# Scores of the first query tile by one 256-column product and a VectorE addition, with that tile taken last

## The chip, the cores and the metric

The kernel runs on one core of one Trainium2 chip. The metric is device time in microseconds (us) of one execution. TensorE (PE in the profile) multiplies matrices into PSUM, VectorE (DVE) and ScalarE (ACT) read PSUM and work element by element, GpSimd (POOL) works on SBUF alone, and SyncE (SP) issues the transfers (DMA).

## What is computed

One transformer block with adaptive layer norm: x is (8, 512, 256) in float32, 16 attention heads of 128, then a routed feed-forward part. The part that matters here is attention, for each of 8 batches and 16 heads:

```
q = jnp.einsum('bsd,hed->bhse', x, W_Q)
k = jnp.einsum('bsd,hed->bhse', x, W_K)
v = jnp.einsum('bsd,hed->bhse', x, W_V)
scores = jnp.einsum('bhse,bhme->bhsm', q, k) * scale
scores = jnp.where(causal, jnp.float32(-1000000000.0), scores)
pattern = jax.nn.softmax(scores, axis=-1)
z = jnp.einsum('bhsm,bhme->bhse', pattern, v)
out = jnp.einsum('bhse,hde->bsd', z, W_O)
```

## The kernel before

The program handles 8 x 16 = 128 heads one after the other; one head is one `step(i, h, b, n, ...)` on each engine, with i from 0 to 127 and h = i mod 16. Every operand of a large product is kept as two float32r parts, hi and lo (the rounded number and what rounding left over), and a product is three matmuls, hi by hi, lo moving, lo stationary (`split_product`, the list `PASSES`, one helper whose line L1156 all of them carry). Each of the three is called a pass here.

The 512 queries of a head are cut into four tiles t of 128. Because of the causal mask, tile t needs only 128 * (t + 1) keys. `scores` takes the tiles in `S_ORDER` = 3, 2, 0, 1, that is 512, 384, 128 and 256 columns. Tile 3 goes to PSUM bank 0, tile 2 to bank 1, tile 0 to the last 128 columns of bank 1, tile 1 to bank 2.

After `scores(i)`, TensorE computes q and k of the next head (`queries_keys`, 12 passes of 512 columns), the output projection of head i - 3 (`project`, 12 passes of 256 columns), and the weighted values of head i - 2 (`weighted_values`, 12 passes). In every odd head it then computes v for two heads at once (`values`, 24 passes of 256 columns), into banks 1 and 2. ScalarE rounds each of these banks to `v_hi` (L672) and VectorE takes the rest to `v_lo` (L965, semaphore `v_split`). So in the even head that follows, the scores may enter bank 1 only after the first `v_lo`, and bank 2 only after the second:

```
if t in (2, 1):
    if h % 2 == 0 and not (first and h == 0):
        pe.wait_ge(v_split, before if t == 2 else i)
```

A wait stands in TensorE's single queue, so all that comes behind it waits too. VectorE reads the scores of a tile with the mask added and the row extreme taken (L918), ScalarE takes the exponential (L645), VectorE the inverse of the sums (L940), GpSimd multiplies by it (L500), VectorE turns the blocks (L894), and SP writes the blocks to DRAM and reads them back in another order (`p_dram`, `pt_lo`), two heads ahead of the weighted values that need them.

Of the kernel before, what the change touches and what calls it, by code (L numbers as in the profile page):

```python
# [19 lines left out]
ALU = mybir.AluOpType  # L20
# [3 lines left out]
F32R = mybir.dt.float32r  # L24

P = 128
# [6 lines left out]
PASSES = ((0, 0), (0, 1), (1, 0))  # L33


S_ORDER = (3, 2, 0, 1)
S_DONE = (1, 2, 2, 3)
S_BANK = {3: 0, 2: 1, 1: 2, 0: 1}
S_COL = {3: 0, 2: 0, 1: 0, 0: 3 * P}
V_BANK = (1, 2)  # L40
QK_BANK = (3, 4)
Z_BANK = 5
# [4 lines left out]

J_ORDER = (0, 1, 3, 2)
J_SLOT = {0: 0, 1: 4, 3: 7, 2: 8}
T_PIECES = ((3, 0, 3), (3, 3, 1), (2, 0, 3), (0, 0, 1), (1, 0, 2))  # L50


def tile_at(i):

    return P * (i * (i + 1) // 2)
# [7 lines left out]
def alone(eng, semaphore, value):  # L63

    eng.wait_ge(semaphore, value)
    eng.nop(nofuse=True)
# [7 lines left out]
def both_layers(nc, shared, x, wqk_d, wv_d, wo_d, c_d, wmod_d, up_d, down_d, small, small_loads, x1, p_dram, out):  # L74


    psum, stage, mod_t, gates, ident, xin, ht32, hts, xres, y, up_loaded, small_loaded, y_free = shared
    wg, bg, b_gate, b_up, b_sup, b_raw = small
    B, SEQ, D = x.shape
# [51 lines left out]
    with ExitStack() as ctx:  # L131
        def sb(name, shape, dt=F32):
            return ctx.enter_context(nc.sbuf_tensor(name, shape, dt))

        def sem(name):
            return ctx.enter_context(nc.semaphore(name))

        def pair_of(name, shape):
            return [sb(name + "_hi", shape, F32R), sb(name + "_lo", shape, F32R)]
# [11 lines left out]
        minus_half = sb("minus_half", [P, NT])  # L151

        qt = pair_of("qt", [P, SEQ])
        kt = pair_of("kt", [P, SEQ])
        v = pair_of("v", [P, NT, 2 * P])
        probs = sb("probs", [P, SW])
        blocks = sb("blocks", [P, QUADS, SLOTS, Q])
# [27 lines left out]
        mask = sb("mask", [P, SEQ])  # L185
# [41 lines left out]
        v_split = sem("v_split")  # L227
        s_psum = sem("s_psum")
        s_masked = sem("s_masked")
        p_exp = sem("p_exp")  # L230
        sum_inv = sem("sum_inv")
        p_norm = sem("p_norm")
# [120 lines left out]
        def _(sp):  # L353
# [12 lines left out]
            def step(i, h, b, n, before, first=False, last=False):  # L366
                two = h % 2
                if last and h == WEIGHTS_AT:
                    weights_to_dram(0)
                sp.wait_ge(blocks_turned, i * len(T_PIECES) + len(T_PIECES))  # L370
                if not first or h >= 2:
# [45 lines left out]
            def weights_to_dram(b):  # L417
                sp.wait_ge(w_rows_ready, b * 2 + 2)
                sp.dma_start(w_dram[b], w_rows[W_RAW:W_RAW + NE, :]).then_inc(w_stored, DMA_INC)
# [38 lines left out]
        def _(pool):  # L458
# [37 lines left out]
            def step(i, h, b, n, before, first=False, last=False):  # L496
                alone(pool, sum_inv, i + 1)
                for t in S_ORDER:
                    row = probs[:, tile_at(t):tile_at(t + 1)]
# [92 lines left out]
        def _(act):  # L592
# [48 lines left out]
            def step(i, h, b, n, before, first=False, last=False):  # L641
                for k, t in enumerate(S_ORDER):
                    act.wait_ge(s_masked, i * NT + k + 1)
# [173 lines left out]
        def _(dve):  # L817
# [21 lines left out]
            def ht_rest(b, n, c):  # L839

                alone(dve, ht_hi, b + 1)
                dve.tensor_tensor(hts[n][1][:, c, :], ht32[:, c, :], hts[n][0][:, c, :],
                                  ALU.subtract).then_inc(ht_split, 1)
# [44 lines left out]
            def turn_blocks(i, t, j, count):  # L888


                dve.wait_ge(p_norm, i * NT + S_ORDER.index(t) + 1)
                at = tile_at(t) + j * P
# [19 lines left out]
            def step(i, h, b, n, before, first=False, last=False):  # L912
                if not first or h >= 1:
                    alone(dve, blocks_turned, i * len(T_PIECES))
                for k, t in enumerate(S_ORDER):
                    alone(dve, s_psum, i * 3 + S_DONE[k])
                    width = P * (t + 1)
                    dve.tensor_tensor_reduce(  # L918
                        out=probs[:, tile_at(t):tile_at(t + 1)],
                        in0=psum[:, S_BANK[t], S_COL[t]:S_COL[t] + width], in1=mask[:, SEQ - width:],  # L920
                        scale=1.0, scalar=HUGE, op0=ALU.add, op1=ALU.min,
                        accum_out=neg_max[:, t:t + 1]).then_inc(s_masked, 1)

                if h in MEASURE_TILES:
                    layer_norm_statistics(b + 1, MEASURE_TILES[h])
                if h in CENTER_TILES:
                    layer_norm_apply(b + 1, CENTER_TILES[h])
                if h in REST_CHUNK:
                    ht_rest(b + 1, 1 - n, REST_CHUNK[h])
                if last and h == GATE_WEIGHTS_AT:  # L930
                    gate_weights_split()
                if last and h == SECOND_MEASURE_AT:
                    second_statistics(1)
                if last and h in SECOND_CENTER:
                    second_apply(1, SECOND_CENTER[h])
                if last and h == WEIGHTS_AT:
                    dve.wait_ge(f_consts, 5)
                    weights(0)
                dve.wait_ge(p_exp, i * NT + NT)
                dve.reciprocal(inv_sum[:], row_sum[:]).then_inc(sum_inv, 1)  # L940
                more = not last or h < H - 1
                if more:
                    qk_lo(i + 1, 0)
                if not first or h >= 1:
                    dve.wait_ge(blocks_stored, i * DMA_INC)
                for k, piece in enumerate(T_PIECES):
                    turn_blocks(i, *piece)
                    if k == 1 and more:
                        qk_lo(i + 1, 1)
                if last and h == LOGITS_AT:  # L950
                    logits_read(0, V_BANK[0])
                if not first or h >= 2:
                    z_lo(i - 2)
                if last and h == LOGITS_AT:
                    dve.wait_ge(f_consts, 5)
                    logits_turned_read(0, V_BANK[1])
                    ranks(0)
                if h == GATE_AT and not first:
                    gate_output(b - 1, b * H)
                if h % 2:  # L960
                    for half in range(2):
                        dve.wait_ge(v_hi, i + half)
                        out = v[1][:, 2 * half:2 * half + 2, :].rearrange("p t n -> p (t n)")
                        hi = v[0][:, 2 * half:2 * half + 2, :].rearrange("p t n -> p (t n)")
                        dve.tensor_tensor(out, psum[:, V_BANK[half], :], hi, ALU.subtract).then_inc(v_split, 1)  # L965
                if first and h == 0:
                    weights_lo(dve, 0, wv_hi, wv_flat, wv_split)
# [184 lines left out]
        def _(pe):  # L1152
            def split_product(out, stationary, moving, start, stop, skip=False):

                for n, (s, m) in enumerate(PASSES):
                    last = pe.matmul(out, stationary(s), moving(m), start=start and n == 0,  # L1156
                                     stop=stop and n == len(PASSES) - 1, skip_group_check=skip)
                return last
# [38 lines left out]
            for k in range(2):  # L1197
                for c in range(DC):
                    last = pe.matmul(psum[0:B, 2, k * D:(k + 1) * D], act_c[:, c, :],
                                     wmod[:, c, (3 * k + 2) * D:(3 * k + 3) * D],  # L1200
                                     start=(c == 0), stop=(c == DC - 1))
# [17 lines left out]
            def scores(i, h, b, before, first, last):  # L1219
                pe.wait_ge(qk_split, i * 2 + 2)  # L1220
                if not first or h >= 1:
                    pe.wait_ge(s_masked, i * NT)
                for t in S_ORDER:
# [3 lines that stand above are left out]
                        if h == TURN_AT + 1:  # L1227
                            pe.wait_ge(ht32_ready, b * DC + DC + (1 if t == 2 else 2))
                        if first and h - 1 in GATES_AT:
                            pe.wait_ge(gate_copied, 2 * GATES_AT.index(h - 1) + (1 if t == 2 else 2))  # L1230
                        if last and h == LOGITS_AT + 1:
                            if t == 2:
                                pe.wait_ge(logit_t_ready, 1)
                            else:
                                pe.wait_ge(logit_read, 1)
                        if last and h == WEIGHTS_AT + 1 and t == 2:
                            pe.wait_ge(w_rows_ready, 2)
                    width = P * (t + 1)
                    done = split_product(psum[:, S_BANK[t], S_COL[t]:S_COL[t] + width],
                                         lambda s: qt[s][:, t * P:(t + 1) * P], lambda m: kt[m][:, 0:width],  # L1240
                                         True, True)
                    if t != 2:
                        done.then_inc(s_psum, 1)

            def weighted_values(i, odd):
# [295 lines left out]
```

## Time and profile before

| | us |
|---|---|
| median of 3 runs | 1547.59 (1545.78 to 1547.67) |
| profiled execution, its time | 1552.31 |
| profiled execution, its span | 1550.3 |
| TensorE busy in the span | 1517.4 (98%), 9432 matmuls |
| VectorE busy | 1035.1 (67%) |
| ScalarE busy | 901.6 (58%) |
| GpSimd busy | 1038.9 (67%) |
| mean granted TensorE clock | 0.995 of 2.4 GHz |

The span runs from the first to the last instruction. The ends of matmuls in the profile are modelled and overlap the next matmul, so what a pass costs is read from one start to the next.

### The profile page before, as it was taken

The page shows a single profiled execution, that of the slowest core. Times are in us where ns is not written, and L with a number is a line of the kernel's source. Part 1 is how long each engine was busy: PE and PEld are TensorE (multiplying, and loading weights), DVE is VectorE, ACT ScalarE, POOL GpSimd, SP SyncE. Part 2 cuts the span into 40 slices and gives each one's busy share as a digit, 9 for nine tenths or more (in the row PEclk, how much of TensorE's full clock was granted, in tenths as well). Part 3 has the DMA queues.
Part 4 walks back from the last instruction along what each step waited for, and adds up shares of the span by engine and source line. Part 5 has one row for each costly group of instructions (what it writes and reads, how often), then busy time and mean ns, then how long its engine had stood idle before and what let it go on. Part 6 is the DMA issues. An engine that isn't in the chain of part 4 may idle for free.

```text
span 1550.3 us, 27516 instructions
## 1 busy us (share of the span) xinstructions
PE 1517.4 (98%) x9432; PEld 1367.2 (88%) x9432; DVE 1035.1 (67%) x2860; ACT 901.6 (58%) x1914; POOL 1038.9 (67%) x1014
## 2 busy tenths in 40 slices
PE   7899999999999999999999999999999989999998
PEld 5789989999998999998999999999999878888887
DVE  5676676767666767675767666766676876656543
ACT  4676556656665666565655656665656664544442
POOL 3897777677777777776777777777778773434332
PEclk9999999999999999999999999999999999999999
DMA  6554545445544454445444544454455442232231
GB/s 252 164 162 137 183 150 171 135 146 152 164 136 140 152 173 138 137 150 163 133 141 150 164 136 137 152 170 146 136 151 178 145 157 82 95 97 82 83 109 41
DMA packets 172430, 220.58 MB, mean 142 GB/s; under 512 B 12331, under 2 KB 168019, under 8 KB 171907
## 3 DMA queue, kind: packets, MB, share of 16 engines
q1 hardware_dynamic: 172290, 218.84, 44.9%
q8 instruction: 74, 1.21, 0.3%
q14 instruction: 66, 0.53, 0.1%
HBM read 126.42 MB, written 92.37 MB: 141 GB/s over the span
## 4 chain that ended last, share of the span: by engine, by line
PE 86%; DMA 4%; DVE 4%; ACT 3%; issue 1%; SPq 1%; POOL 0%; POOLq 0%; DVEq 0%
PE psum L1156 83%; DMA p_dram<-blocks 2%; DMA pt_lo<-p_dram 2%; ACT probs L645 1%; DVE blocks L894 1%; SPq L382 1%; ACT pt_hi L620 1%; PE psum L1165 1%; PE psum L1323 1%; DVE kt_lo L849 0%; DMA stage<-in_wo 0%; DVE qt_lo L849 0%; PE psum L1317 0%; DVE z_lo L900 0%; ACT qt_hi L615 0%
## 5 line engine op out<-in xcount | busy, mean ns | idle before, releaser
L500 POOL TENSOR_SCALAR probs<-probs,inv_sum 128x512 f32<-128x512 f32 (+3 forms) x512 | 262.9, 533 | 267.3 <-DVE inv_sum L940 267.3
L487 POOL TENSOR_TENSOR pt_lo<-pt_lo,pt_hi 128x1280 fp32r<-128x1280 f32 x128 | 378.5, 2957 | 29.3 <-ACT pt_hi L620 28.6
L645 ACT ACTIVATE probs<-probs,neg_max 128x512 f32<-128x512 f32 (+3 forms) x512 | 281.8, 552 | 176.9 <-DVE neg_max L918 176.9
L620 ACT ACTIVATE pt_hi<-pt_lo 128x1280 fp32r<-128x1280 f32 x128 | 163.1, 1274 | 152.1 <-DMA pt_lo<-p_dram 151.7
L894 DVE STREAM_TRANSPOSE blocks<-probs 128x384 f32<-128x384 f32 (+2 forms) x640 | 236.6, 416 | 9.2 <-POOL probs L500 8.4
L918 DVE CUSTOM_DVE_ANT_0 probs<-psum,mask 128x512 f32<-128x512 f32 (+3 forms) x512 | 220.7, 485 | 6.9 <-PE psum L1156 6.2
L1156 PE MATMUL psum<-ht_hi,ws_hi 128*128 128x512 f32 x512 | 202.6, 396 | 0.0
L1156 PE MATMUL psum<-ht_lo,ws_hi 128*128 128x512 f32 x512 | 202.2, 395 | 0.0
L1156 PE MATMUL psum<-ht_hi,ws_lo 128*128 128x512 f32 x512 | 202.1, 395 | 0.0
L900 DVE TENSOR_TENSOR z_lo<-psum,z_hi 128x512 fp32r<-128x512 f32 x128 | 88.4, 691 | 161.2 <-ACT z_hi L626 161.0
L1156 PE MATMUL psum<-kt_hi,qt_hi 128*128 128x512 f32 (+3 forms) x512 | 171.0, 334 | 14.2 <-DVE v_lo L965 7.2
L481 POOL TENSOR_TENSOR ws_lo<-wqk,ws_hi 128x512 fp32r<-128x512 f32 x128 | 165.0, 1289 | 19.5 <-POOL ws_hi L479 3.6
L1156 PE MATMUL psum<-pt_lo,v_hi 128*128 128x512 f32 (+3 forms) x512 | 166.0, 324 | 0.0
L1156 PE MATMUL psum<-pt_hi,v_lo 128*128 128x512 f32 (+3 forms) x512 | 165.7, 324 | 0.0
L1156 PE MATMUL psum<-kt_lo,qt_hi 128*128 128x512 f32 (+3 forms) x512 | 165.7, 324 | 0.0
L1156 PE MATMUL psum<-kt_hi,qt_lo 128*128 128x512 f32 (+3 forms) x512 | 165.5, 323 | 0.0
L1156 PE MATMUL psum<-pt_hi,v_hi 128*128 128x512 f32 (+3 forms) x512 | 165.5, 323 | 0.0
L1156 PE MATMUL psum<-wo_hi,z_hi 128*128 128x256 f32 x512 | 144.4, 282 | 3.9 <-DVE z_lo L900 3.9
L1156 PE MATMUL psum<-wo_lo,z_hi 128*128 128x256 f32 x512 | 143.7, 281 | 0.0
L1156 PE MATMUL psum<-wo_hi,z_lo 128*128 128x256 f32 x512 | 143.5, 280 | 0.0
L1156 PE MATMUL psum<-wv_hi,ht_hi 128*128 128x256 f32 x512 | 141.8, 277 | 0.0
L1156 PE MATMUL psum<-wv_lo,ht_hi 128*128 128x256 f32 x512 | 141.3, 276 | 0.0
(189 smaller groups left out, 3859.6 us busy)
## 6 DMA issues: line engine op xcount, KB each, us to landing
p_dram<-blocks SPq DMA_DIRECT2D x128, 640.0 KB, 3.1
pt_lo<-p_dram SPq DMA_DIRECT2D x512, 160.0 KB, 3.1
wqk<-w_dram SPq DMA_DIRECT2D x8, 768.0 KB, 5.0
stage<-w_dram SPq DMA_DIRECT2D x8, 768.0 KB, 5.1
xin<-in_x SPq DMA_DIRECT2D x8, 512.0 KB, 4.7
xres<-in_x SPq DMA_DIRECT2D x8, 512.0 KB, 5.3
x_dram<-y SPq DMA_DIRECT2D x8, 512.0 KB, 4.3
xin<-x_dram SPq DMA_DIRECT2D x8, 512.0 KB, 4.4
```

Source lines behind the costliest of these rows:

```text
L382: sp.dma_start(pt_lo[two][c * Q:(c + 1) * Q].bitcast(F32).rearrange("p r s q -> p r (s q)"), p_dram[two, c].rearrange("(r i) n -> i r n", ...
L481: pool.tensor_tensor(ws[1][:], src, ws[0][:], ALU.subtract).then_inc(w_staged, 1)
L487: pool.tensor_tensor(flat[1], flat[1].bitcast(F32), flat[0], ALU.subtract).then_inc(pt_split, 1)
L500: pool.tensor_scalar(row, row, inv_sum[:, t:t + 1], 1.0, ALU.mult, ALU.mult).then_inc(p_norm, 1)
L620: act.activation(pt_hi[h % 2][:].rearrange("p r s q -> p (r s q)"), pt_lo[h % 2][:].bitcast(F32).rearrange("p r s q -> p (r s q)"), ACT.Copy)\
L645: act.activation(row, row, ACT.Exp, bias=neg_max[:, t:t + 1], scale=-1.0, accum_out=row_sum[:, t:t + 1]).then_inc(p_exp, 1)
L894: dve.transpose(blocks[:, :, first:first + 3 * (count - 1) + 1:3, :].rearrange("p c j q -> p j c q"), probs[:, at:at + count * P].rearrang ...
L900: dve.tensor_tensor(z[1][:], psum[:, Z_BANK, :], z[0][:], ALU.subtract).then_inc(z_split, 1)
L918: dve.tensor_tensor_reduce(out=probs[:, tile_at(t):tile_at(t + 1)], in0=psum[:, S_BANK[t], S_COL[t]:S_COL[t] + width], in1=mask[:, SEQ - w ...
L1156: last = pe.matmul(out, stationary(s), moving(m), start=start and n == 0, stop=stop and n == len(PASSES) - 1, skip_group_check=skip)
L1165: last = pe.transpose(psum[:, banks[c], t * P:(t + 1) * P], xin[:, t, c * P:(c + 1) * P], ident[:])
L1323: last = pe.matmul(psum[:, bank, :], wg2[:, c, :], hts[b % 2][m][:, c, :], start=c == 0 and m == 0, stop=c == DC - 1 and m == 1)
```

## The change

Tile order becomes 3, 2, 1, 0. Tile 0 moves from bank 1 into columns 256 to 511 of bank 2, behind tile 1. The two parts of k now lie in one buffer, so that one moving operand of 256 columns holds the first 128 keys of k_hi and of k_lo. For tile 0 one pass multiplies q_hi by both and writes two neighbouring blocks of 128 columns; a second pass of 128 columns adds q_lo by k_hi to the first block. VectorE then adds the second block and the mask into `probs` (a new instruction, with a semaphore `s_cross` of its own) and uses that sum where the mask stood.

```
-S_ORDER = (3, 2, 0, 1)
-S_DONE = (1, 2, 2, 3)
-S_BANK = {3: 0, 2: 1, 1: 2, 0: 1}
-S_COL = {3: 0, 2: 0, 1: 0, 0: 3 * P}
+S_ORDER = (3, 2, 1, 0)
+S_DONE = (1, 2, 3, 3)
+S_BANK = {3: 0, 2: 1, 1: 2, 0: 2}
+S_COL = {3: 0, 2: 0, 1: 0, 0: 2 * P}
...
-T_PIECES = ((3, 0, 3), (3, 3, 1), (2, 0, 3), (0, 0, 1), (1, 0, 2))
+T_PIECES = ((3, 0, 3), (3, 3, 1), (2, 0, 3), (1, 0, 2), (0, 0, 1))
...
-        kt = pair_of("kt", [P, SEQ])
+        kt_both = sb("kt", [P, 2, SEQ], F32R)
+        kt = [kt_both[:, part, :] for part in range(2)]
...
+                    addend = mask[:, SEQ - width:]
+                    if t == 1:
+                        dve.tensor_tensor(probs[:, tile_at(0):tile_at(1)], psum[:, S_BANK[0], S_COL[0] + P:S_COL[0] + 2 * P],
+                                          mask[:, SEQ - P:], ALU.add).then_inc(s_cross, 1)
+                    if t == 0:
+                        alone(dve, s_cross, i + 1)
+                        addend = probs[:, tile_at(0):tile_at(1)]
                     dve.tensor_tensor_reduce(
                         out=probs[:, tile_at(t):tile_at(t + 1)],
-                        in0=psum[:, S_BANK[t], S_COL[t]:S_COL[t] + width], in1=mask[:, SEQ - width:],
+                        in0=psum[:, S_BANK[t], S_COL[t]:S_COL[t] + width], in1=addend,
...
-                    done = split_product(psum[:, S_BANK[t], S_COL[t]:S_COL[t] + width],
-                                         lambda s: qt[s][:, t * P:(t + 1) * P], lambda m: kt[m][:, 0:width],
-                                         True, True)
-                    if t != 2:
+                    out = psum[:, S_BANK[t], S_COL[t]:S_COL[t] + width]
+                    if t == 0:
+                        pe.matmul(psum[:, S_BANK[0], S_COL[0]:S_COL[0] + 2 * P], qt[0][:, 0:P], kt_both[:, :, 0:P],
+                                  start=False, stop=False, skip_group_check=True)
+                        done = pe.matmul(out, qt[1][:, 0:P], kt[0][:, 0:P], start=False, stop=True, skip_group_check=True)
+                    else:
+                        done = split_product(out, lambda s: qt[s][:, t * P:(t + 1) * P], lambda m: kt[m][:, 0:width],
+                                             True, t != 1, skip=t == 1)
+                    if t != 1:
                         done.then_inc(s_psum, 1)
```

TensorE's queue before, in the scores of the even head 2 (out<-moving,stationary, then the output's size, then the semaphores waited for):

```order
L1156 MATMUL psum<-kt_hi,qt_hi 128x384 [waits v_split]
L1156 MATMUL psum<-kt_lo,qt_hi 128x384
L1156 MATMUL psum<-kt_hi,qt_lo 128x384
L1156 MATMUL psum<-kt_hi,qt_hi 128x128
L1156 MATMUL psum<-kt_lo,qt_hi 128x128
L1156 MATMUL psum<-kt_hi,qt_lo 128x128
L1156 MATMUL psum<-kt_hi,qt_hi 128x256 [waits v_split]
L1156 MATMUL psum<-kt_lo,qt_hi 128x256
L1156 MATMUL psum<-kt_hi,qt_lo 128x256
L1156 MATMUL psum<-ht_hi,ws_hi 128x512 [waits w_staged]
```

The same place of TensorE's queue in the changed kernel, where the helper's line is L1165 and both parts of k are called `kt`:

```order
L1165 MATMUL psum<-kt,qt_hi 128x384 [waits v_split]
L1165 MATMUL psum<-kt,qt_hi 128x384
L1165 MATMUL psum<-kt,qt_lo 128x384
L1165 MATMUL psum<-kt,qt_hi 128x256 [waits v_split]
L1165 MATMUL psum<-kt,qt_hi 128x256
L1165 MATMUL psum<-kt,qt_lo 128x256
L1250 MATMUL psum<-kt,qt_hi 128x256
L1252 MATMUL psum<-kt,qt_lo 128x128
L1165 MATMUL psum<-ht_hi,ws_hi 128x512 [waits w_staged]
```

The second wait for `v_split` has moved: three passes stood between the 384-column passes and that wait, now none does, and the passes of tile 0 (two in place of three) stand behind it.

VectorE's queue before, in the same head, from the second and last `v_lo` to the inverse of the sums (the rows without inputs fetch the row extreme of the row above):

```order
L965 TENSOR_TENSOR v_lo<-psum,v_hi 128x512 [waits v_hi] x2
L918 ISA probs,neg_max<-psum,mask 128x512 [waits blocks_turned,s_psum]
L918 ISA neg_max 128x1
L918 ISA probs,neg_max<-psum,mask 128x384 [waits s_psum]
L918 ISA neg_max 128x1
L918 ISA probs,neg_max<-psum,mask 128x128 [waits s_psum]
L918 ISA neg_max 128x1
L918 ISA probs,neg_max<-psum,mask 128x256 [waits s_psum]
L918 ISA neg_max 128x1
L940 RECIPROCAL inv_sum<-row_sum 128x4 [waits p_exp]
```

The same place in the changed kernel:

```order
L974 TENSOR_TENSOR v_lo<-psum,v_hi 128x512 [waits v_hi] x2
L927 ISA probs,neg_max<-psum,mask 128x512 [waits blocks_turned,s_psum]
L927 ISA neg_max 128x1
L927 ISA probs,neg_max<-psum,mask 128x384 [waits s_psum]
L927 ISA neg_max 128x1
L922 TENSOR_TENSOR probs<-psum,mask 128x128 [waits s_psum]
L927 ISA probs,neg_max<-psum,mask 128x256
L927 ISA neg_max 128x1
L927 ISA probs,neg_max<-psum,probs 128x128 [waits s_psum,s_cross]
L927 ISA neg_max 128x1
L949 RECIPROCAL inv_sum<-row_sum 128x4 [waits p_exp]
```

The new addition (L922) stands third and now waits for the last pass of tile 0; the 256-column tile keeps its place after it, and the 128-column tile comes last.

## Rows read from the trace of the kernel before

**Rows 1.** The page: busy time by engine, and the chain that ended last.

```profile
PE 1517.4 (98%) x9432; PEld 1367.2 (88%) x9432; DVE 1035.1 (67%) x2860; ACT 901.6 (58%) x1914; POOL 1038.9 (67%) x1014
...
PE 86%; DMA 4%; DVE 4%; ACT 3%; issue 1%; SPq 1%; POOL 0%; POOLq 0%; DVEq 0%
```

**Rows 2.** Timeline of odd head 71: start, length (us), engine, line, operation, out<-in.

```profile
709.39 0.22 PE L1156 MATMUL psum<-kt_hi,qt_hi 128*128 128x128 f32 x1
...
709.67 0.34 PE L1156 MATMUL psum<-kt_hi,qt_hi 128*128 128x256 f32 x1
...
710.08 0.40 PE L1156 MATMUL psum<-ht_hi,ws_hi 128*128 128x512 f32 x1
```

**Rows 3.** The same timeline: twelve projection passes, first and end; 128-column passes.

```profile
712.85 0.28 PE L1156 MATMUL psum<-wo_hi,z_hi 128*128 128x256 f32 x1
...
714.27 0.40 PE L1156 MATMUL psum<-pt_hi,v_hi 128*128 128x512 f32 x1
...
715.57 0.27 PE L1156 MATMUL psum<-pt_lo,v_hi 128*128 128x128 f32 x1
...
715.79 0.34 PE L1156 MATMUL psum<-pt_hi,v_hi 128*128 128x256 f32 x1
```

**Rows 4.** Timeline around the scores of even head 78, all engines.

```profile
780.00 0.28 PE L1156 MATMUL psum<-wv_hi,ht_lo 128*128 128x256 f32 x1
...
780.32 0.60 ACT L672 ACTIVATE v_hi<-psum 128x512 fp32r<-128x512 f32 x1 [0.76 <-PE psum L1156]
...
780.95 0.69 DVE L965 TENSOR_TENSOR v_lo<-psum,v_hi 128x512 fp32r<-128x512 f32 x1 [0.67 <-ACT v_hi L672]
...
781.34 0.22 PE L1156 MATMUL psum<-kt_hi,qt_hi 128*128 128x128 f32 x1
...
781.69 0.38 PE L1156 MATMUL psum<-kt_hi,qt_hi 128*128 128x256 f32 x1
...
782.15 0.39 PE L1156 MATMUL psum<-ht_hi,ws_hi 128*128 128x512 f32 x1
```

**Rows 5.** Timeline: second v_lo and first 256-column pass, even head 4.

```profile
67.92 0.69 DVE L965 TENSOR_TENSOR v_lo<-psum,v_hi 128x512 fp32r<-128x512 f32 x1 [0.67 <-ACT v_hi L672]
...
68.67 0.38 PE L1156 MATMUL psum<-kt_hi,qt_hi 128*128 128x256 f32 x1
```

**Rows 6.** The same two rows in even head 124.

```profile
1219.58 0.69 DVE L965 TENSOR_TENSOR v_lo<-psum,v_hi 128x512 fp32r<-128x512 f32 x1 [0.67 <-ACT v_hi L672]
...
1220.32 0.38 PE L1156 MATMUL psum<-kt_hi,qt_hi 128*128 128x256 f32 x1
```

**Rows 7.** Groups of VectorE by shape: busy us, mean ns of one, idle before.

```profile
L900 DVE TENSOR_TENSOR z_lo<-psum,z_hi 128x512 fp32r<-128x512 f32 x128 | 88.4, 691 | 161.2 <-ACT z_hi L626 161.0
...
L918 DVE CUSTOM_DVE_ANT_0 probs<-psum,mask 128x128 f32<-128x128 f32 x128 | 36.6, 286 | 0.0
```

**Rows 8.** Timeline of VectorE, head 77: last tile's row extreme, inverse of sums.

```profile
772.57 0.08 DVE L918 DVE_READ_ACCUMULATOR2_ANT neg_max<- 128x1 f32 x1
773.84 0.18 DVE L940 RECIPROCAL inv_sum<-row_sum 128x4 f32<-128x4 f32 x1 [1.19 <-ACT probs L645]
```

**Rows 9.** Timeline of ScalarE in the same head: exponentials of 128 and 256 columns.

```profile
772.83 0.39 ACT L645 ACTIVATE probs<-probs,neg_max 128x128 f32<-128x128 f32 x1
...
773.22 0.49 ACT L645 ACTIVATE probs<-probs,neg_max 128x256 f32<-128x256 f32 x1
```

**Rows 10.** Waits: who waited for whom, us in total, times, longest.

```profile
PE psum L1156 <- DVE v_lo L965: 7.2, 7, 2.0
```

**Rows 11.** The chain that ended last, in order of time, around the stalled head 72.

```profile
702.17 2.29 ACT probs L645 x8
...
708.02 5.31 DMA p_dram<-blocks
...
721.00 0.61 DVE v_lo L965
...
721.65 5.81 PE psum L1156 x21
```

More of the change, by code:

```diff
@@ L229, in both_layers @@
         s_masked = sem("s_masked")
+        s_cross = sem("s_cross")
         p_exp = sem("p_exp")
```

## Prediction

> **What bounds the kernel now.** I read the page first. TensorE is busy 98% of the span and the chain that ended last lies on it for 86% [rows 1]; no other engine comes near. So a change pays or costs by what it does to the distance between one TensorE pass and the next, and work on other engines counts only where TensorE waits for it.
>
> Next I read the timeline of a head in which nothing waits. In odd head 71 the first pass of tile 0 starts at 709.39, the first of tile 1 at 709.67, and the next product (the first of `queries_keys`) at 710.08 [rows 2]. Tile 0 and tile 1, six passes, take 0.69 us. Two prices come from the same timeline: twelve passes of 256 columns go from 712.85 to 714.27, 0.118 us each, and two passes of 128 columns from 715.57 to 715.79, 0.11 us each [rows 3]. A pass of 128 columns is hardly cheaper than one of 256. That is where the change finds its gain: it trades three short passes for one long and one short.
>
> Then I looked at a head in which a wait stands, the even head 78 [rows 4]. Read its rows as one chain. The last pass of `values` starts at 780.00; ScalarE, which had sat idle for TensorE, rounds the second bank at 780.32; VectorE, idle for ScalarE, takes the rest at 780.95 and ends at 781.64; TensorE's first pass of tile 1 starts at 781.69, which is 0.05 later. Nothing in that chain has slack: each link waited for the one before, back to TensorE's own last pass of `values`. Meanwhile TensorE did tiles 3 and 2 and, from 781.34, tile 0. From the start of tile 0 to the start of tile 1 it took 0.35 us, against 0.28 in the odd head: so tile 0 nearly fills the time until bank 2 comes free. From the release at 781.69 to the next product at 782.15 the three passes of tile 1 take 0.46, since the first also has its weights to load. Tile 0 and 1 together take 0.81 there.
>
> The same holds from head 4 [rows 5] to head 124 [rows 6]: in each the first pass of tile 1 starts 0.05 to 0.06 after the second `v_lo` ends. Of the 64 even heads I count 55, these two the first and the last, in which bank 2 comes free only after tile 0 has begun, so that tile 1 would have to wait if it stood in the place of tile 0. The other 9 were held up before that, in tile 3 or 2, or have no v ahead of them.
>
> **The change part by part.** *Odd heads, and the 9 even ones.* Removed: three 128-column passes. Added: one of 256 and one of 128. Tiles 1 and 0 are then four passes of 256 and one of 128: 4 x 0.118 + 0.11 = 0.58, against 0.69. Gain 0.11 us in each of 128 - 55 = 73 heads, 7.9 us.
>
> *The 55 even heads.* Tile 1 now follows tile 2 at once, so TensorE reaches the wait for `v_split` at the place where tile 0 began, 781.34 in head 78, and stands there until 781.69, because the release is set by the end of `values` and not by the scores. Then come the three passes of tile 1 in 0.46, and only then tile 0 in 0.118 + 0.11. Together 0.35 + 0.46 + 0.23 = 1.04, against 0.81: a loss of 0.23 us in each, 12.5 us in all. The work of tile 0 that used to fill the wait now stands behind it. Everything else of TensorE is queued behind these passes and starts later by as much.
>
> *Sum of the two:* 12.5 - 7.9 = +4.6 us.
>
> *What gives some of it back.* In a few even heads TensorE is held at tile 2 by the first `v_lo`: 7 such waits, 7.2 us together, the longest 2.0 [rows 10]. Around head 72 the chain that ended last shows why: exponentials at 702.17, the store of the blocks from 708.02 for 5.31 us, the load after it, and so on to `v_lo` at 721.00 and TensorE at 721.65 [rows 11]. That chain starts from a `v_lo` and does not pass through the scores of tiles 0 and 1, so a TensorE that arrives 0.23 - 0.11 = 0.12 later only waits 0.12 less: 7 x 0.12 = 0.8 us back. Net +3.8 us.
>
> *Price of the last pass.* No row shows a 128-column pass followed by one of 512 columns. By the row for two 128-column passes it is 0.11; by halving a 256-column pass it would be 0.06 [rows 3]. I take 0.11, as its neighbours in the rows are 128-column passes themselves, each with a weight load in front. With 0.06 each head would be 0.05 better. The Trainium skill, "TensorE: Matmul & The Clock Gate", section "Back-to-back issue gap", gives N / 2.4 + 2.5 ns for an isolated warm matmul, some 56 ns at 128 columns; the trace's 0.11 disagrees with that for a stream in which each pass loads weights of its own, and by the page's figure the sum would come out below zero, near the second rival.
>
> *Price of the two-part moving operand.* A pass over 2 x 128 columns at two places of `kt` is not in the trace. It costs between one 256-column pass (0.12) and two of 128 (0.22) [rows 3]. I take 0.12: the moving operands of the weighted values already come in pieces of 32 columns, and their 128-column passes are those of 0.11 above.
>
> *VectorE.* Added per head: one addition of 128 columns from PSUM and a wait for its own result. The nearest rows are the 128-column reduction from PSUM, 286 ns, and the 512-column two-input operation from PSUM, 691 ns [rows 7]; I take 0.29, as the width is the first one's. What covers it is ScalarE. In head 77 VectorE has the last row extreme at 772.65 and then sits idle 1.19 us for ScalarE before the inverse [rows 8]; ScalarE begins the last tile only at 773.22 [rows 9], 0.57 later. With the 128-column tile last, ScalarE would reach it 0.10 later still (0.49 for the 256-column exponential in place of 0.39 for the other), and its extreme would be there at 772.94. Even at 691 ns the addition would be late by 0.02. The wait for `s_cross` lies behind the 256-column reduction and costs nothing. So I cost all of it at zero; without that cover the inverse of the sums, GpSimd's multiplication, the blocks and the store of that head would each be 0.3 late, which TensorE meets two heads later and feels only where a stall like that of head 72 stands.
>
> **The rivals.** *The wait does not bind* (the other side): if bank 2 came free 0.35 us earlier than now, all 128 heads would gain 0.11, -13.8 us, 1533.8. It decides from a release before 781.34 in a head like 78. Against it: ScalarE waited 0.76 for TensorE and VectorE 0.67 for ScalarE ahead of that release [rows 4], and nothing in the change moves `values` against the scores.
>
> *The last pass is cheap*, 0.06: the loss in the 55 is 0.18, the gain in the 73 is 0.16, net -1.7, with the give-back -2.5 us: 1545.1. For it speaks only that no row shows that neighbour; against it the 0.11 of the rows.
>
> *VectorE's addition reaches the stalls*: 7 x 0.3 = 2.1 us on top, 1553.5. For it: the stalled chain does pass through VectorE's and ScalarE's work on the scores [rows 11]; against it the 0.57 of cover.
>
> *The two-part operand costs two passes*: 0.33 lost in the 55, nothing gained in the 73, +17 us, 1565.
>
> **How the numbers follow.** The profiled execution took 1552.31 us, so the sum gives 1556.1 for one like it; it lies 4.7 above the median of the runs shown, 1547.59, and what is added does not depend on that, so I forecast 1547.6 + 3.8 = 1551.4 us. About 0.2%, 3.1 us, is what a measurement can tell here, and the forecast is barely over it.
>
> Chances: the forecast case 0.63 (its own range 1549 to 1553.5, above 1550.7 in six of ten), the cheap last pass 0.15, VectorE in the stalls 0.12, the two-part operand 0.05, the wait that does not bind 0.05. Slower: 0.38 + 0.11 + 0.05 = 0.54. Same: 0.25 + 0.09 of the cheap pass + 0.01 = 0.35. Faster: 0.06 of the cheap pass + 0.05 = 0.11. The range leaves out the last two cases and reaches from the cheap pass to past the stalls: 1544.5 to 1555.
>
> **What the profile after would show.** If I am right, odd heads take some 0.58 from the first pass of tile 1 to the next product. In even heads the first pass of tile 1 starts 0.05 after the second `v_lo`, with TensorE standing some 0.35 before it, and the next product follows 0.69 after that start. VectorE's idle time before the inverse shrinks by some 0.3 a head and the time of the inverse in the head stays. I am wrong if tile 1 starts in even heads without that gap, if the new 256-column pass stands apart from its neighbours by more than 0.12, or if the next product starts 0.06 after the last pass. The weakest point is the balance: two terms of 12.5 and 7.9 us of opposite sign, in which 0.02 us a head already moves 2.6 us.

## The result, and the profile after

The changed kernel takes 1554.20 us (median of 5 runs, 1553.11 to 1555.01), the kernel before 1547.59 (5 runs, 1545.78 to 1548.45). The ratio is 1.0037, with a 95% interval of 1.0024 to 1.0049: slower by 3.7 to 7.6 us. The forecast was slower by 3.8.

TensorE has 128 matmuls fewer (9304) and is busy for less of the span (97%), yet the kernel is slower. The waits of the changed kernel by who waited for whom (us in total, times, longest) say where to look; `PEld` is the weight load of TensorE, L974 the line of `v_lo`:

```profile
PEld psum L1165 <- DVE v_lo L974: 37.9, 67, 2.4
...
PE psum L1165 <- DVE v_lo L974: 15.9, 60, 2.0
```

Seven such waits of the matmuls, 7.2 us, have become 60, 15.9 us [rows 10]. The seven all stand at tile 2. Of the 60, four do (heads 2, 18, 68 and 126, 5.1 us together); the other 56 are new ones at tile 1. The modelled ends of matmuls hide a part of each; the starts show all of it. This is the timeline of even head 78 in the changed kernel, the counterpart of [rows 4]:

```profile
781.14 0.69 DVE L974 TENSOR_TENSOR v_lo<-psum,v_hi 128x512 fp32r<-128x512 f32 x1 [0.39 <-ACT v_hi L674]
...
781.35 0.34 PE L1165 MATMUL psum<-kt,qt_lo 128*128 128x384 f32 x1
...
781.88 0.50 PE L1165 MATMUL psum<-kt,qt_hi 128*128 128x256 f32 x2 [0.19 <-DVE v_lo L974]
...
782.34 0.28 PE L1250 MATMUL psum<-kt,qt_hi 128*128 128x256 f32 x1
...
782.46 0.22 PE L1252 MATMUL psum<-kt,qt_lo 128*128 128x128 f32 x1
...
782.52 0.45 PE L1165 MATMUL psum<-ht_hi,ws_hi 128*128 128x512 f32 x1
...
782.80 0.40 PE L1165 MATMUL psum<-ht_lo,ws_hi 128*128 128x512 f32 x1
```

The last pass of tile 2 starts at 781.35. In the kernel before it starts at

```profile
781.16 0.33 PE L1156 MATMUL psum<-kt_hi,qt_lo 128*128 128x384 f32 x1
```

and the next pass 0.18 later, at 781.34 [rows 4], so TensorE is ready for tile 1 at 781.53. It starts at 781.88, 0.05 after `v_lo` ends at 781.83, and tile 0 comes behind it. TensorE stands for 0.35 us where tile 0 used to be.

What a head costs is best read from the first pass of its scores to the first pass of the next. Heads 76 (even), 77 (odd) and the start of 78, and heads 4 and 126, first in the kernel before:

```profile
67.09 0.39 PE L1156 MATMUL psum<-kt_hi,qt_hi 128*128 128x512 f32 x1
...
761.20 0.39 PE L1156 MATMUL psum<-kt_hi,qt_hi 128*128 128x512 f32 x1
...
769.35 0.40 PE L1156 MATMUL psum<-kt_hi,qt_hi 128*128 128x512 f32 x1
...
780.12 0.39 PE L1156 MATMUL psum<-kt_hi,qt_hi 128*128 128x512 f32 x1
...
1240.12 0.50 PE L1156 MATMUL psum<-kt_hi,qt_hi 128*128 128x512 f32 x1 [0.83 <-DVE kt_lo L849]
```

and in the changed kernel:

```profile
67.06 0.39 PE L1165 MATMUL psum<-kt,qt_hi 128*128 128x512 f32 x1
...
761.27 0.39 PE L1165 MATMUL psum<-kt,qt_hi 128*128 128x512 f32 x1
...
769.65 0.40 PE L1165 MATMUL psum<-kt,qt_hi 128*128 128x512 f32 x1
...
780.31 0.39 PE L1165 MATMUL psum<-kt,qt_hi 128*128 128x512 f32 x1
...
1242.25 0.50 PE L1165 MATMUL psum<-kt,qt_hi 128*128 128x512 f32 x1 [0.63 <-DVE kt L851]
```

The even head went from 8.15 to 8.38 us, the odd one from 10.77 to 10.66; the medians of the even and of the odd heads from 4 to 125 moved by as much (8.15 to 8.38, 10.77 to 10.65). The 122 heads from 4 to 126 take 1173.0 us before and 1175.2 after. In both, 61 times the pair of heads does not make up the whole: 61 x 18.92 = 1154.1 leaves 18.9 us before, 61 x 19.04 = 1161.4 leaves 13.8 after (a hundredth of a microsecond in the pair is 0.6 in the rest). That rest is the work of single heads (transposes and the like, which both have) and the stalls that hit a few heads. It is used below as a measure of the stalls, by comparison only.

### The profile page after: what moved, and what is told of

Read it like the earlier page. It is cut to its first block, busy times and chain, and to the rows that moved or that the text cites. A ratio compares the mean times of both kernels' runs of the same rounds, so it can differ in the third digit from the quotient of the medians.

```text
span 1552.9 us, 27516 instructions
## 1 busy us (share of the span) xinstructions
PE 1510.0 (97%) x9304; PEld 1344.2 (87%) x9304; DVE 1057.4 (68%) x2988; ACT 900.2 (58%) x1914; POOL 1040.8 (67%) x1014
## 4 chain that ended last, share of the span: by engine, by line
PE 84%; DVE 6%; ACT 4%; DMA 3%; POOL 1%; issue 1%; SPq 1%; POOLq 0%; DVEq 0%
PE psum L1165 80%; DVE v_lo L974 3%; ACT v_hi L674 2%; DMA p_dram<-blocks 1%; DMA pt_lo<-p_dram 1%; PE psum L1250 1%; ACT probs L647 1%; DVE blocks L896 1%; PE psum L1174 1%; PE psum L1337 1%; PE psum L1252 0%; SPq L384 0%; DMA stage<-in_wo 0%; DVE xin L836 0%; PE psum L1331 0%
## 5 line engine op out<-in xcount | busy, mean ns | idle before, releaser
L1165 PE MATMUL psum<-kt,qt_hi 128*128 128x512 f32 (+2 forms) x768 | 205.8, 349 | 23.4 <-DVE v_lo L974 15.9
L1165 PE MATMUL psum<-ht_hi,ws_hi 128*128 128x512 f32 x512 | 209.1, 408 | 0.0
L927 DVE CUSTOM_DVE_ANT_0 probs<-psum,mask 128x512 f32<-128x512 f32 (+2 forms) x384 | 201.6, 549 | 5.6 <-PE psum L1165 5.6
L1165 PE MATMUL psum<-ht_hi,ws_lo 128*128 128x512 f32 x512 | 201.5, 393 | 0.0
L1165 PE MATMUL psum<-ht_lo,ws_hi 128*128 128x512 f32 x512 | 201.4, 393 | 0.0
L1165 PEld LDWEIGHTS psum<-kt,qt_hi 128*128 128x128 f32 x768 | 129.4, 188 | 59.4 <-DVE v_lo L974 37.9
L1165 PE MATMUL psum<-pt_lo,v_hi 128*128 128x512 f32 (+3 forms) x512 | 166.0, 324 | 0.0
L1165 PE MATMUL psum<-pt_hi,v_hi 128*128 128x512 f32 (+3 forms) x512 | 165.8, 324 | 0.0
L1165 PE MATMUL psum<-pt_hi,v_lo 128*128 128x512 f32 (+3 forms) x512 | 165.8, 324 | 0.0
L1165 PE MATMUL psum<-wo_hi,z_hi 128*128 128x256 f32 x512 | 144.2, 282 | 4.6 <-DVE z_lo L902 4.6
L1165 PE MATMUL psum<-wo_lo,z_hi 128*128 128x256 f32 x512 | 143.3, 280 | 0.0
L1165 PE MATMUL psum<-wo_hi,z_lo 128*128 128x256 f32 x512 | 143.1, 280 | 0.0
L1165 PE MATMUL psum<-wv_hi,ht_hi 128*128 128x256 f32 x512 | 141.9, 277 | 0.0
L1165 PE MATMUL psum<-wv_lo,ht_hi 128*128 128x256 f32 x512 | 141.3, 276 | 0.0
L1165 PE MATMUL psum<-wv_hi,ht_lo 128*128 128x256 f32 x512 | 141.3, 276 | 0.0
```

The source lines that it names most:

```text
L927: dve.tensor_tensor_reduce(out=probs[:, tile_at(t):tile_at(t + 1)], in0=psum[:, S_BANK[t], S_COL[t]:S_COL[t] + width], in1=addend, scale=1 ...
```

## The experiments

All times are medians beside the kernel before on the same chip, which took 1548.38 us (23 runs, 1543.88 to 1552.69) beside the first four and 1549.08 (23 runs, 1542.44 to 1554.48) beside the last four. Theory A: the wait for bank 2 now stands ahead of tile 0, which costs even heads 0.23 us, and the product gains 0.11 in odd ones. Rival B: VectorE's addition costs the time. Rival C: the new product is slow.

**The order alone.**

```
-S_ORDER = (3, 2, 0, 1)
+S_ORDER = (3, 2, 1, 0)
...
-S_BANK = {3: 0, 2: 1, 1: 2, 0: 1}
-S_COL = {3: 0, 2: 0, 1: 0, 0: 3 * P}
+S_BANK = {3: 0, 2: 1, 1: 2, 0: 2}
+S_COL = {3: 0, 2: 0, 1: 0, 0: 2 * P}
...
-                    if t != 2:
+                    if t != 1:
```

> The kernel before with nothing but the new tile order 3, 2, 1, 0 and tile 0 in bank 2; tile 0 still takes three passes of 128 columns and VectorE adds nothing. Theory A (the wait for bank 2 now stands ahead of tile 0): even heads 0.35 + 0.46 + 0.34 = 1.15 us against 0.81, so +0.34 us in some 60 of them, odd heads unchanged: +20 us, about 1568. Rival B (the loss is VectorE's addition): no change, 1547 to 1549. Rival C (the new product itself is slow): no change either.

Measured: 1564.48 us, ratio 1.0103 (1.0080 to 1.0125), +16 us. The starts of heads 76, 77 and 78 in this kernel:

```profile
766.19 0.39 PE L1156 MATMUL psum<-kt_hi,qt_hi 128*128 128x512 f32 x1
...
774.65 0.40 PE L1156 MATMUL psum<-kt_hi,qt_hi 128*128 128x512 f32 x1
...
785.42 0.39 PE L1156 MATMUL psum<-kt_hi,qt_hi 128*128 128x512 f32 x1
```

Even 8.46, odd 10.77 as before. The order alone, with no addition and no new product, loses 0.31 us in this even head, 0.33 in the median of the even heads from 4 to 124, near the 0.34 expected. B and C had expected no change here; the loss comes from the order. The total is some 4 us short of +20. The rest is 13 us, less than the 18.9 before: part of it had been stalls at tile 2, which the wait at tile 1 has taken the place of.

**VectorE's addition taken out.**

```
-                    if t == 1:
-                        dve.tensor_tensor(probs[:, tile_at(0):tile_at(1)], psum[:, S_BANK[0], S_COL[0] + P:S_COL[0] + 2 * P],
-                                          mask[:, SEQ - P:], ALU.add).then_inc(s_cross, 1)
-                    if t == 0:
-                        alone(dve, s_cross, i + 1)
-                        addend = probs[:, tile_at(0):tile_at(1)]
```

> The changed kernel without VectorE's addition and its semaphore: the cross term of q_hi and k_lo is left out of tile 0's scores, which get the mask alone as before. TensorE's passes are unchanged. Theory A: the addition is covered by ScalarE, so this is within 1.5 us of the changed kernel's 1554.2. Rival B: the addition of 0.29 us reaches the path in most heads, so the time falls by 5 us or more, to 1549 or less.

Measured: 1553.57 us, ratio 1.0030 (1.0020 to 1.0040). The interval overlaps that of the changed kernel, and the heads are as long as there (8.38 and 10.65 us). B, which had expected 5 us or more, falls. The prediction's own rival, 2.1 us by way of the stalls, is too small for these two medians to tell, so the profile has to say. The timeline of VectorE in the changed kernel shows the cover, in head 78:

```profile
782.83 0.29 DVE L922 TENSOR_TENSOR probs<-psum,mask 128x128 f32<-128x128 f32 x1
783.03 0.41 DVE L927 CUSTOM_DVE_ANT_0 probs<-psum,mask 128x256 f32<-128x256 f32 x1
...
783.58 0.09 DVE L927 DVE_READ_ACCUMULATOR2_ANT neg_max<- 128x1 f32 x1
784.79 0.18 DVE L949 RECIPROCAL inv_sum<-row_sum 128x4 f32<-128x4 f32 x1 [1.13 <-ACT probs L647]
```

The addition takes 287 ns in the mean, and VectorE still sits idle 1.13 us for ScalarE ahead of the inverse. The inverse starts 2.96 us after the end of `v_lo` (784.79 - 781.83). In the kernel before it starts at

```profile
784.61 0.18 DVE L940 RECIPROCAL inv_sum<-row_sum 128x4 f32<-128x4 f32 x1 [1.33 <-ACT probs L645]
```

which is 2.97 us after the end of `v_lo` at 781.64 [rows 4]. In the median of the even heads from 4 to 124 it is 2.97 us in both kernels, so the addition does not reach the inverse. It takes 0.20 us of the idle time (1.33 to 1.13), where the prediction had some 0.3: the next instruction starts 0.20 after the addition does (782.83 to 783.03).

**The wait filled, without and with the change.** In even heads three passes of the next head's q go ahead of tile 1:

```
                 for t in S_ORDER:
+                    if t == 1 and h % 2 == 0:
+                        queries_keys(i + 1, n, ((0, 0),))
...
+                elif h % 2 == 0:
+                    queries_keys(i + 1, n, ((0, 1), (1, 0), (1, 1)))
                 else:
                     queries_keys(i + 1, n)
```

where `queries_keys` takes a list of (q or k, half of the model's columns). In the kernel before:

> The kernel before with three 512-column passes of the next head's q (0.69 us) moved in even heads from behind the scores to just ahead of tile 1, so that they fill the time until bank 2 comes free. Theory A: tile 1 no longer waits and its weights load under other work; even heads 0.69 for tiles 0 and 1 in place of 0.81, -0.12 us in some 60 heads: -7 us, about 1540.5. Rival: the later scores delay VectorE and the blocks, and stalls take the gain back: 1547 or more.

Measured: 1543.47 us, ratio 0.9966 (0.9955 to 0.9977), -5 us, so it stays below the rival's 1547. Its heads 76 and 77 take 8.01 and 10.78 us:

```profile
757.97 0.39 PE L1156 MATMUL psum<-kt_hi,qt_hi 128*128 128x512 f32 x1
...
765.98 0.40 PE L1156 MATMUL psum<-kt_hi,qt_hi 128*128 128x512 f32 x1
...
776.76 0.39 PE L1156 MATMUL psum<-kt_hi,qt_hi 128*128 128x512 f32 x1
```

In the changed kernel:

> The changed kernel with the same three passes of q moved ahead of tile 1 in even heads. Theory A: without the wait the change gains in every head: tiles 1 and 0 take 0.58 us in even heads (0.81 in the kernel before, 1.05 in the changed one) and in odd heads 0.58 against 0.69; against the kernel before -0.23 x 60 - 0.11 x 64 = -21 us, about 1527; against the same move without the change -14 us. Rival C (the product is slow) or B (the addition): no better than the same move without the change, 1540 or more.

Measured: 1536.93 us, ratio 0.9921 (0.9904 to 0.9938), -11 us. Heads 76 and 77 take 7.92 and 10.65 us:

```profile
749.96 0.39 PE L1165 MATMUL psum<-kt,qt_hi 128*128 128x512 f32 x1
...
757.88 0.40 PE L1165 MATMUL psum<-kt,qt_hi 128*128 128x512 f32 x1
...
768.53 0.39 PE L1165 MATMUL psum<-kt,qt_hi 128*128 128x512 f32 x1
```

So once the wait is filled, the change that cost 0.37% gains about 0.45% (0.9921 against 0.9966). C, which had expected no gain over the same move without the change, falls, and the sign of the change is seen to hang on whether the wait is filled. But 21 us had been expected, and half of that is missing; the heads are as short as expected, and the table below shows where most of it is.

**The product in another bank.** Tile 0 in the bank of k, order 3, 0, 2, 1, so that VectorE adds and reads tile 0 second, with one more wait:

```
+S_ORDER = (3, 0, 2, 1)
+S_BANK = {3: 0, 2: 1, 1: 2, 0: 4}
...
                 for k in range(2):
+                    if k and i:
+                        pe.wait_ge(s_masked, (i - 1) * NT + 2)
```

> The new product and VectorE's addition without the new place behind bank 2: tile 0 goes to the bank of the next head's k, which is free during the scores, and the order is 3, 0, 2, 1, so that tile 1 alone stands behind the second wait; the products into that bank wait until VectorE has read tile 0. Theory A: odd heads -0.12 us as in the changed kernel; in even heads tile 1 still starts when bank 2 comes free, so they stay at 8.15 us a head: -7 us in all, 1541. Rival (the product is not what gains in odd heads, or tile 0 elsewhere brings a new wait): 1547 or more.

Measured: 1552.33 us, ratio 1.0024 (1.0011 to 1.0037), slower. Its heads 76 and 77 take 8.13 and 10.64 us, as A has it:

```profile
756.89 0.39 PE L1164 MATMUL psum<-kt,qt_hi 128*128 128x512 f32 x1
...
765.02 0.40 PE L1164 MATMUL psum<-kt,qt_hi 128*128 128x512 f32 x1
...
775.66 0.39 PE L1164 MATMUL psum<-kt,qt_hi 128*128 128x512 f32 x1
```

The rival's new wait is there all the same. In head 83, VectorE first finishes the gating of a batch and begins the scores late, and the product of k stands for it:

```profile
822.82 1.28 DVE L909 TENSOR_TENSOR y<-psum,gates 128x512 f32<-128x512 f32 x2
...
825.27 0.08 DVE L926 DVE_READ_ACCUMULATOR2_ANT neg_max<- 128x1 f32 x1
...
825.41 0.50 PE L1164 MATMUL psum<-ht_hi,ws_hi 128*128 128x512 f32 x1 [0.66 <-DVE neg_max L926]
```

Its waits name 10 such stalls of the matmuls, 10.2 us, the longest 4.2:

```profile
PE psum L1164 <- DVE neg_max L926: 10.2, 10, 4.2
```

Seven of the ten stand at the same place of a batch as head 83 (heads 19, 35 and so on to 115), the longest in head 125. The expected 7 us are gone in them.

**The same with the wait filled.**

> The kernel of the run before in this list (tile 0 in the bank of k, order 3, 0, 2, 1) with the three passes of q ahead of tile 1 in even heads. Theory A: even heads come to 7.92 us as in the changed kernel with that move, odd ones to 10.65; what stalls give back decides, 1533 to 1538. Rival: VectorE's reading of tile 0 now holds up the product of k, and it is above 1541.

Measured: 1546.12 us, ratio 0.9982 (0.9967 to 0.9997). Heads 76 and 77 came to 7.91 and 10.64 us:

```profile
750.29 0.39 PE L1164 MATMUL psum<-kt,qt_hi 128*128 128x512 f32 x1
...
758.20 0.40 PE L1164 MATMUL psum<-kt,qt_hi 128*128 128x512 f32 x1
...
768.84 0.39 PE L1164 MATMUL psum<-kt,qt_hi 128*128 128x512 f32 x1
```

The same stalls (10 again, 10.6 us) took back most of the gain. Both theories said something true here, and the rival decided the time.

**Two passes of q in place of three.**

> The changed kernel with two of the three passes of q (0.46 us) moved ahead of tile 1 in even heads: they reach 0.1 us beyond the release of bank 2. Theory A: even heads at 7.92 us as with three passes. If the stalls that took back half of the gain there come from the later scores of tile 1, they shrink and it is 1 to 4 us faster than with three, 1533 to 1536; if they come from TensorE being earlier as a whole, it is the same, 1537.

Measured: 1533.82 us, ratio 0.9906 (0.9890 to 0.9923). This is the fastest kernel of the study, 0.9% below the kernel before and 1.3% below the changed one. Its interval overlaps that of the kernel with three passes, so whether tile 1's later scores cost anything is not settled. Its heads:

```profile
65.30 0.39 PE L1165 MATMUL psum<-kt,qt_hi 128*128 128x512 f32 x1
...
746.73 0.39 PE L1165 MATMUL psum<-kt,qt_hi 128*128 128x512 f32 x1
...
754.65 0.40 PE L1165 MATMUL psum<-kt,qt_hi 128*128 128x512 f32 x1
...
765.30 0.39 PE L1165 MATMUL psum<-kt,qt_hi 128*128 128x512 f32 x1
...
1220.21 0.50 PE L1165 MATMUL psum<-kt,qt_hi 128*128 128x512 f32 x1 [0.64 <-DVE kt L851]
```

Even 7.92, as forecast, and odd 10.65. From head 4 to 126: 1154.9 us, less 61 x 18.57 = 1132.8, leaves 22.1.

**The kernel before once more.**

> The kernel before once more, for a second profile. Theory A: even heads at 8.15 us and odd at 10.77 as in the first; the heads in which TensorE is held at tile 2 are other ones and fewer or more, so that the time differs by some us while the heads in between do not.

Measured: 1545.34 us in one run, 7.0 less than the run of the first profile (1552.31). Heads 76 and 77 take 8.14 and 10.78 us, the rest is 14.3 us in place of 18.9.

The same starts, read in each kernel (us; the rest is heads 4 to 126 less 61 pairs):

| kernel | even head | odd head | rest | profiled run | median |
|---|---|---|---|---|---|
| before, two profiles | 8.15, 8.14 | 10.77, 10.78 | 18.9, 14.3 | 1552.3, 1545.3 | 1547.6 to 1549.1 |
| changed | 8.38 | 10.66 | 13.8 | 1554.9 | 1554.2 |
| order alone | 8.46 | 10.77 | 13.1 | 1564.6 | 1564.5 |
| before, wait filled | 8.01 | 10.78 | 23.6 | 1548.4 | 1543.5 |
| changed, three passes fill | 7.92 | 10.65 | 24.0 | 1537.4 | 1536.9 |
| changed, two passes fill | 7.92 | 10.65 | 22.1 | 1532.1 | 1533.8 |
| tile 0 in the bank of k | 8.13 | 10.64 | 30.5 | 1552.7 | 1552.3 |
| the same, wait filled | 7.91 | 10.64 | 36.1 | 1546.6 | 1546.1 |

Two profiles are of executions well above their medians: the first of the kernel before, by 4.7 us, and the one of the kernel before with the wait filled, by 4.9. Their rests are too high for the median by up to as much.

The shorter the pair of heads, the more of it comes back as rest: 13 to 14 us where the pair is longest, 22 to 24 where it is shortest. More than half of these differences are single heads in which TensorE is held at tile 2 by the first `v_lo`. From the starts of tile 2 in the even heads from 4 to 124, these holds sum to 5.2 and 2.2 us in the two profiles before, 2.6 in the changed kernel, 0.2 with the order alone, 7.9 in the kernel before with the wait filled, and 8.0 and 6.9 in the changed kernel with three and two passes. In head 72 such a hold ends the blocks' way through DRAM [rows 11]. That a shorter pair leaves this chain less time agrees with the table; the transfers themselves were not changed in any run, so this remains a reading. The last two rows hold the new wait of their kernels besides. A bank 2 that itself comes free earlier was not tried.

## Why the prediction was right, and where it was short

**Direction and mechanism: right.** The measured 1554.20 us lies inside the range of 1544.5 to 1555, but above the 1549 to 1553.5 of the forecast case, and slower had been given a chance of 0.54 only. The decisive step, that `v_split` is set by `values` and so tile 0 falls out of the time that it filled, is in the rows (tile 1 starts 0.05 after `v_lo`, 0.35 after TensorE is ready, and by 0.26 to 0.35 in 57 even heads) and was tested from both sides: the order alone is slower, and filling the wait turns the change into a gain. The two terms come apart as well: with the order alone odd heads stay at 10.77 us, and with the product in another bank they fall to 10.64 while even heads stay near 8.15.

**Even heads, 0.23 us lost:** measured 8.38 - 8.15 = 0.23. **Odd heads, 0.11 gained:** 10.77 - 10.66 = 0.11.

**The count of heads: close, though not the same heads.** The prediction let 55 even heads lose and had the other 9 gain 0.11 like odd ones. By the starts in the changed kernel, 57 even heads stand at tile 1 for 0.26 to 0.35 us, two (40 and 102) for 0.07, and five (0, 2, 18, 68 and 126) not at all. Five heads that were held at tile 2 in the profile of before and so counted out (24, 46, 72, 94 and 104) now stand at tile 1; three of the 55 (40, 68 and 102) are held at tile 2 instead. With 57 and 71: 57 x 0.23 - 71 x 0.11 = +5.3 us, against the 4.6 of the sum. A stall seen in one profile was treated as a lasting property of its head; in the second profile of the kernel before, 94 and 104 are not held at tile 2, 12, 56 and 60 are, and head 72 waits 0.4 us there in place of 2.0.

**The give-back of 0.8 us:** it cannot be told from the runs. The holds at tile 2 sum to 5.2 us in one profile before, 2.2 in the other and 2.6 after, so two profiles of one kernel differ by more than the term.

**The size:** forecast +3.8 us, measured +6.6 between the medians with an interval of 3.7 to 7.6, so the forecast is at its edge. Of the 2.8 us between them, 0.7 are the count of heads and 0.8 the give-back if there was none. What is left, 1.3 us, is a hundredth of a microsecond a head and is not explained here.

**The last pass, 0.11 us:** right, though the starts seem to say 0.06 (782.46 to 782.52). That start was named in the prediction as a sign of being wrong, and the sign misled: the next product's first pass then takes 0.28 to its successor (782.52 to 782.80) where a 512-column pass takes 0.23. So the next product starts 0.64 us after tile 1 in even head 78 and 0.53 in the median of the odd heads, where 0.69 and 0.58 had been forecast, and the missing 0.05 comes one pass later. In the median of the odd heads from 5 to 123, the second pass of that product starts 0.93 us after the first pass of tile 0 before the change, and 0.82 after the first pass of tile 1 with it, so 0.11 is gained. Tiles 1 and 0 then take 0.69 - 0.11 = 0.58, which less four passes of 0.118 is 0.11. The rows of odd head 71 in the kernel before had the same shift:

```profile
709.45 0.27 PE L1156 MATMUL psum<-kt_lo,qt_hi 128*128 128x128 f32 x1
709.56 0.27 PE L1156 MATMUL psum<-kt_hi,qt_lo 128*128 128x128 f32 x1
709.67 0.34 PE L1156 MATMUL psum<-kt_hi,qt_hi 128*128 128x256 f32 x1
709.84 0.28 PE L1156 MATMUL psum<-kt_lo,qt_hi 128*128 128x256 f32 x1
...
710.08 0.40 PE L1156 MATMUL psum<-ht_hi,ws_hi 128*128 128x512 f32 x1
710.32 0.40 PE L1156 MATMUL psum<-ht_lo,ws_hi 128*128 128x512 f32 x1
```

The first 128-column pass, at 709.39 [rows 2], lasts 0.06 to the next start, and the first 256-column pass behind the three takes 0.17 in place of 0.118. The Trainium skill, "TensorE: Matmul & The Clock Gate", section "Back-to-back issue gap", gives some 56 ns for a 128-column matmul by itself; the single distance between starts agrees with that here, the head as a whole does not. The Trainium skill says in the same place that this figure counts too little at small sizes in a stream with weight loads. So the prediction's sum by that figure used it where the Trainium skill does not.

**The two-part operand, 0.12:** right (782.34 to 782.46). **VectorE at nothing:** right, by the run without the addition, as far as its interval reaches, and by the 2.97 us from `v_lo` to the inverse in both kernels.

## What to carry to other kernels

In an engine with one queue, work that stands ahead of a wait may be free: before shortening or moving it, find what ends the wait and whether that end moves too. Here the same edit cost 0.37% or gained 0.45%, by whether something else filled the 0.35 us. Price a sequence of short passes over the whole repeating unit and not from one start to the next, and count stalls that hit single heads as a spread, since the next run has them in part elsewhere.

## What was not expected of the hardware

The distance between two starts can be shifted from one pass to the next: 0.06 us after a 128-column pass, and then 0.28 for a 512-column one in place of 0.23. And of 21 us that the pair of heads gave when the wait was filled, some 11 showed in the time; the profiles put most of the remainder into stalls of single heads.
